# Layer 1's first batch prepared beside layer 0's last batch, and whole-number weights in two rounded halves

### What is the reference?

```python
def fake_quant_w(w):                       # whole numbers (wq - zp) times one step
    delta = (max(w) - min(w)) / 255
    zp = round(-min(w) / delta)
    wq = clip(round(w / delta) + zp, 0, 255)
    return w + stop_gradient((wq - zp) * delta - w)
x = layernorm(cross_attn0(x, ctx) + x) * gamma + beta
n = layernorm(x, ln1_g, ln1_b)
x = cross_attn(n, n, q1, k1, v1, o1, o1_b) + x        # softmax(q k / sqrt(16)) v
x = cross_attn(layernorm(x, ln2_g, ln2_b), ctx, q2, k2, v2, o2, o2_b) + x
x = geglu_ff(layernorm(x, ln3_g, ln3_b), ff1, ff1_b, ff2, ff2_b) + x
```

### What does the change do?

- The norm, the turns, the q and k projections, their three-way split and the stores of batch 0 of layer 1 are issued inside layer 0's last batch (heads 6 and 7 and the key and value stage), in buffers of their own. Only batch 0's value projections stay behind layer 0.
- The norm of batch 1 moves into the first places of layer 1, three parts to a place; the places of the side work move by a few tiles.
- The weights q1, k1, v1, q2, k2, v2 and ff1 are kept as whole numbers in fp32r; their steps go into the scale of the read out of PSUM, into q, or into ff2. The normed input is split into a high and a low fp32r half: ScalarE writes the high one, VectorE makes the low one with two instructions. A projection is four fp32r matmuls instead of two f32 ones.
- The key and value tiles of layer 0 take three matmuls instead of five.
- One buffer of values (`vc`) instead of two; ff1 is parked in four pieces.

```diff
-SELF_AT = {1: -12, 2: 0, 3: 12}
-EARLY = {"a.t0": 0, "a.t1": 0, "a.q0": 1, "a.q1": 2, "a.k0": 3, "a.k1": 4, "a.v0": 6, "a.v1": 7}
-CROSS_AT = {0: 25, 1: 42, 2: 60, 3: 74}
+SELF_AT = {2: 3, 3: 16}
+EARLY = {"a.t0": 3, "a.t1": 4, "a.q0": 6, "a.q1": 7, "a.k0": 8, "a.k1": 9, "a.v0": 10, "a.v1": 11}
+CROSS_AT = {0: 30, 1: 46, 2: 62, 3: 78}
...
+NORM_AT = {}
+for b in range(1, NB):
+    for n in range(2 * NORM_PARTS + 1):
+        NORM_AT.setdefault(n // 3 if b == 1 else SELF_AT[b] + n, []).append((b, n))
...
             def project(key, w, col):
 
                 o = begin_side(key)
-                wait_turned(key[0], key[1][0])
+                pe.wait_ge(s["x_lo"], TURN_INDEX[key[0], key[1][0] + ".t1"] + 1)
                 for k in range(2):
-                    mm = pe.matmul(bank(o), w[:, k, span(col, P)], xt1[:, k, :], start=(k == 0), stop=(k == 1))
+                    for part, x in enumerate((xhiA, xloA) if early(key) else (xhi, xlo)):
+                        mm = pe.matmul(bank(o), w(k, span(col, P)), x[:, k, :], start=(k + part == 0),
+                                       stop=(k + part == 2))
...
+            def turned_low(key):
...
+                dve.wait_ge(s["x_hi"], n + 1)
...
+                dve.tensor_scalar(xt[:], ps[:, SIDE_AT[key], :], lng[:, 2 * st, k:k + 1], lng[:, 2 * st + 1, k:k + 1],
+                                  ALU.mult, ALU.add).then_inc(side_free[SIDE_AT[key]], 1)
+                wait_side_free(dve, key)
+                dve.tensor_tensor(lo[:, k, :], xt[:], hi[:, k, :].bitcast(F32), ALU.subtract).then_inc(s["x_lo"], 1)
...
             # TensorE, layer 0's value tile
-                        pe.matmul(o, cA_hi[:, key], wvA_hi[:], start=True, stop=False)
-                        pe.matmul(o, cA_lo[:, key], wvA_hi[:], start=False, stop=False)
-                        pe.matmul(o, cA_hi[:, key], wvA_lo[:], start=False, stop=False)
-                        pe.matmul(o, cB2[:, key], wvB2[:], start=False, stop=False)
-                        pe.matmul(o, cB2[:, key], wvB_lo[:], start=False, stop=True).then_inc(s["v_mm"], 1)
+                        pe.matmul(o, cA_hi[:, key], wvA[:], start=True, stop=False)
+                        pe.matmul(o, cA_lo[:, key], wvA[:], start=False, stop=False)
+                        pe.matmul(o, cB2[:, key], wvB2[:], start=False, stop=True).then_inc(s["v_mm"], 1)
...
             # VectorE, layer 0's last batch, at step k of head h
+                    n = {(H0 - 2, 1): 0, (H0 - 2, 2): 1, (H0 - 2, 11): 2, (H0 - 2, 12): 3, (H0 - 1, 0): 4, (H0 - 1, 1): 5,
+                         (H0 - 1, 2): 6, (H0 - 1, 3): 7, (H0 - 1, 4): 8}.get((h, k))
+                    if n is not None and n <= NORM_PARTS:
+                        first_norm(0, n)
+                    elif n is not None:
+                        norm(0, "a", n - NORM_PARTS - 1)
+                    if (h, k) == (H0 - 1, 8):
+                        turned_low((0, "a.t0"))
+                        turned_low((0, "a.t1"))
+                    if (h, k) == (H0 - 1, 11):
+                        rest((0, "a.q0"))
...
             # TensorE, layer 0's last batch
+                        if last and not following:
+                            for name in {6: ("a.t0", "a.t1"), 9: ("a.q0",)}.get(k, ()):
+                                side((0, name))
...
+                    if last and pos == V_FIRST + LOOP_TILES - 1:
+                        pe.wait_ge(s["rec_done"], NB * H0 + 1)
+                        side((0, "a.q1"))
+                        side((0, "a.k0"))
...
+                if last:
+                    side((0, "a.k1"))
...
             pe.wait_ge(s["b_open"], 1)
-            for key in side_at(BEFORE):
-                side(key)
...
+            for name in ("a.v0", "a.v1"):
+                side((0, name))
...
             # VectorE, layer 1
             dve.wait_ge(s["b_open"], 1)
-            for part in range(NORM_PARTS + 1):
-                first_norm(0, part)
-            for part in range(NORM_PARTS):
-                norm(0, "a", part)
-            rest((0, "a.q0"))
...
-            low((0, "a.k1"))
-            for part in range(NORM_PARTS + 1):
-                first_norm(1, part)
-            for part in range(NORM_PARTS):
-                norm(1, "a", part)
             for n in range(chunks_of(0)):
                 chunk_maximum1(0, n)
```

More of the change, by code:

```diff
@@ L124 @@
 SPLITS = [key for key in SIDE if key[1][2] in "qkx"]
+TURNS = [key for key in SIDE if key[1][2] == "t"]
+TURN_INDEX = {key: n for n, key in enumerate(TURNS)}
 SPLIT_INDEX = {key: n for n, key in enumerate(SPLITS)}
@@ L129, with early, stage_use @@
 STG = 3
+NORM_AT = {}
+for b in range(1, NB):
+    for n in range(2 * NORM_PARTS + 1):
+        NORM_AT.setdefault(n // 3 if b == 1 else SELF_AT[b] + n, []).append((b, n))
+def early(key):
+    return key[0] == 0 and key[1][0] == "a"
+def stage_use(n):
+    return n // 2 + 1 if n < 4 else (n - 4) // STG + 1
 DEN_AT, REC_AT, MULT_AT = {}, {}, {}
@@ L281, in program, with flat, scale, stage @@
         st_stored = [sem(f"st_stored{i}") for i in range(STG)]
+        sa_stored = [sem(f"sa_stored{i}") for i in range(2)]
         qs_loaded = [sem(f"qs_loaded{i}") for i in range(QSLOTS)]
         block = ctx.enter_context(nc.Block())
[L285 to L289, removed]
+        def flat(w):
+            return w[:].rearrange("p k n -> p (k n)")
+        weights = [*(flat(raw) for raw, _ in squares), flat(ro[0]), flat(ro[1]),
+                   rk[:, 0, :], rk[0:DB, 1, :], rv[:, 0, :], rv[0:DB, 1, :], *(raw[:] for raw, _ in ff1), flat(w2)]
+        STEP = (0, 1, 2, 3, 4, 5, 6, 6, 8, 8, 15, 15, 15, 15, 14)
+        STEP_FF1 = 15
+        steps = {**{i: flat(w) for i, (_, w) in enumerate(squares)}, **{i: weights[i] for i in range(6, 10)},
+                 **{10 + i: w[:] for i, (_, w) in enumerate(ff1)}}
+        def scale(c):
+            return qd[:, 0, c:c + 1]
+        def stage(n):
+            return stgA[n % 2] if n < 4 else stg[(n - 4) % STG]
+        def stored(n):
+            return sa_stored[n % 2] if n < 4 else st_stored[(n - 4) % STG]
+        def remainder(n):
+            return xt1A if n < 4 else sr[n % 2]
+        def score_scale(key):
+            return fold[:, 0:1] if key[1][0] == "a" else fold[:, 1:2]
         def span(s0, n):
@@ L384, in _, with store_stack @@
             load_a(1)
-            def layer0_batch(b, first, last):
+            def store_stack(key):
+                b, name = key
+                n, i = SPLIT_INDEX[key], int(name[3])
+                dst = {"q": stack_q, "k": stack_k, "x": stack_x}[name[2]][b, 2 * i:2 * i + 2]
+                sp.wait_ge(s["lo_done"], n + 1)
+                for r0, rn, s0, sn in KRUNS if name[2] == "k" else QRUNS:
+                    for r in range(rn):
+                        sp.dma_start(dst[:, :, r0 + r].rearrange("g h d n -> (g h) d n"), stage(n)[:, s0 + r % sn, :]) \
+                          .then_inc(stored(n), 16)
+            def layer0_batch(b, first, last):
+                if last:
+                    sp.wait_ge(s["ctx_hi"], 3 * NB)
+                    sp.wait_ge(s["ctx_lo"], 2 * NB)
+                    sp.wait_ge(s["ctx_mask"], NB)
+                    sp.wait_ge(s["keys_ready"], 3 * NB)
+                    sp.wait_ge(s["xr_stored"], 16 + 16)
+                    sp.dma_start(xr0[:], residual[0]).then_inc(s["xr_back0"], 16)
                 for h in range(2, H0):
@@ L429, in store_values @@
                     sp.dma_start(vdst[:, span(k0, kn), :], vst[:, span(k0, kn), :]).then_inc(s["vx_stored"], 16)
+                if last:
+                    sp.wait_ge(s["norm_ready"], 1)
+                    sp.dma_start(residual[0], xr0[:]).then_inc(s["xr0_stored"], 16)
+                    store_stack((0, "a.q0"))
                 store_values(0, V_FIRST)
@@ L439, in layer0_batch @@
                             sp.dma_start(dst[:, r0 + r], stk[i][:, s0 + r % sn, :]).then_inc(s[stored], 16)
+                if last:
+                    store_stack((0, "a.q1"))
                 store_values(V_FIRST, KT - V_FIRST)
+                if last:
+                    store_stack((0, "a.k0"))
+                    store_stack((0, "a.k1"))
                 sp.wait_ge(s["xr_ready"], b + 1 + 1)
@@ L460, in _ @@
             sp.sem_inc(s["b_open"], 1)
[L463 to L475, removed]
             def stacks_stored(b, names):
@@ L502, in load_values @@
                     return
[L503 to L507, removed]
+                sp.dma_start(vc[:], values_x[batch_of(u)][:, :, span(G * DH1 * (u % NG), G * DH1)]) \
+                  .then_inc(s["vc_loaded"], 16)
             load_queries(0)
@@ L511, in _ @@
             load_key_heads(1, range(G))
+            sp.wait_ge(s["xr0_stored"], 16)
+            for b in range(NB):
+                sp.dma_start(xres[b][:], residual[b]).then_inc(s[f"xr_back{b}"], 16)
             load_queries(2)
             load_key_heads(2, range(2))
```

(222 more changed lines are left out.)

554 lines of the change are left out of this document (220 added, 334 removed).

### What does the profiler show before the change?

The page is one execution under the profiler, slowest core; times in us unless marked ns, Lnnn a source line. Parts: engine busy times, 40 slices in busy tenths (PEclk is TensorE's granted clock), DMA queues, the critical chain, the costliest instruction groups (busy, mean ns, idle before and its releaser), DMA issues.

```text
span 2962.4 us, 36484 instructions
## 1 busy us (share of the span) xinstructions
PE 2708.0 (91%) x12260; PEld 1639.9 (55%) x12260; DVE 2073.6 (70%) x3779; ACT 1286.6 (43%) x2304; POOL 339.4 (11%) x208
## 2 busy tenths in 40 slices
PE   3798998999989999999998488889999999999898
PEld 3576877887778777777777223323323233233225
DVE  3799876788768887678883676777777567566532
ACT  0132333333333333333333156663576656656661
POOL 2799001000020000100000100011001000000000
PEclk7799999999999999999999599998999999999999
DMA  8000403001020010200003424332233113113100
GB/s 260 7 15 4 143 12 115 4 7 40 11 99 20 7 40 11 93 26 7 4 1 108 142 78 113 108 105 56 60 78 79 32 32 86 32 32 78 24 14 17
DMA packets 126586, 162.97 MB, mean 55 GB/s; under 512 B 39880, under 2 KB 101068, under 8 KB 124624
## 3 DMA queue, kind: packets, MB, share of 16 engines
q1 hardware_dynamic: 125936, 160.64, 19.0%
q0 software_dynamic: 512, 0.53, 0.1%
HBM read 104.51 MB, written 60.56 MB: 56 GB/s over the span
## 4 chain that ended last, share of the span: by engine, by line
PE 78%; DVE 13%; issue 3%; ACT 2%; SPq 2%; DMA 2%; DVEq 0%; POOL 0%; ACTq 0%; POOLq 0%
PE ps L1080 9%; PE ps L1054 7%; PE ps L1096 7%; PE ps L969 5%; PE ps L852 3%; DVE nmp L1631 3%; PE ps L853 3%; PE ps L854 3%; PE ps L837 3%; PE ps L856 3%; PE ps L855 3%; PE ps L841 3%; PE ps L838 3%; PE ps L839 3%; PE ps L840 3%; PE ps L806 3%
## 5 line engine op out<-in xcount | busy, mean ns | idle before, releaser
L1283 ACT ACTIVATE pe<-ps 128x512 f32<-128x512 f32 x1088 | 583.0, 601 | 315.0 <-PE ps L1096 312.5
L1631 DVE TENSOR_REDUCE nmp<-ps 128x1 f32<-128x401 f32 x1024 | 510.6, 567 | 266.0 <-PE ps L1054 265.6
L1156 ACT ACTIVATE pt<-ps 128x512 f32<-128x512 f32 x416 | 248.7, 598 | 883.3 <-PE ps L841 823.7
L1054 PE MATMUL ps<-ks,qs 96*128 96x401 bf16 (+1 forms) x1280 | 425.3, 362 | 60.2 <-DMA ks<-stack_k 18.3
L1096 PE MATMUL ps<-qs,ks 104*128 104x512 bf16 x1088 | 410.8, 391 | 39.3 <-ACT pe L1283 37.5
L1441 DVE TENSOR_TENSOR acc<-acc,pt 128x512 f32<-128x512 f32 x384 | 276.1, 719 | 203.1 <-ACT ph L1157 195.8
L1054 PEld LDWEIGHTS ps<-ks,qs 96*128 96x128 bf16 x1280 | 126.1, 99 | 363.2 <-DVE nmp L1631 198.2
L1443 DVE TENSOR_TENSOR pl<-pt,ph 128x512 fp32r<-128x512 f32 x416 | 301.5, 725 | 0.0
L1383 DVE TENSOR_REDUCE nmp<-ps 128x1 f32<-128x402 f32 x512 | 271.7, 569 | 26.7 <-PE ps L782 26.3
L1096 PEld LDWEIGHTS ps<-qs,ks 104*128 104x128 bf16 x1088 | 105.0, 98 | 267.7 <-ACT pe L1283 165.7
L1157 ACT ACTIVATE ph<-ps 128x512 fp32r<-128x512 f32 x416 | 246.7, 593 | 0.0
(11 more groups left out here) (223 smaller groups left out, 4109.7 us busy)
## 6 DMA issues: line engine op xcount, KB each, us to landing
ks<-stack_kx SPq DMA_DIRECT2D x64, 364.0 KB, 5.6
stack_kx<-stk SPq DMA_DIRECT2D x48, 416.0 KB
abuf<-scr_a SPq DMA_DIRECT2D x32, 256.0 KB, 2.7
rB<-rden_d SPq DMA_DIRECT2D x32, 256.0 KB, 4.6
ks<-stack_k SPq DMA_DIRECT2D x64, 112.0 KB, 3.7
vc<-values_x SPq DMA_DIRECT2D x16, 416.0 KB, 9.8
stack_q<-stg SPq DMA_DIRECT2D x48, 128.0 KB
stack_k<-stg SPq DMA_DIRECT2D x48, 128.0 KB
```

The costliest lines, as they stand in the source:

```text
L1054: pe.matmul(bank(CHUNK_BANKS[slot % CHUNK_DEPTH], kn), qs[0:MROW, u % QSLOTS, i, span(P * q, P)], ks[0:MROW, key_slot(u, i), span(k0, kn)] ...
L1283: sc.activation(pe1[:, n % 8, :], ps[:, SCORE_BANKS[n % SCORE_DEPTH], :], ACT.Exp, scale=DH1 ** -0.5) \
L1631: dve.tensor_reduce(dst, ps[:, o, 0:m], AX.X, ALU.max, negate=True).then_inc(s["c_free"], 1)
```

### What were the times without the change?

| | |
|---|---|
| time, median of 3 (lowest, highest) | 2961.36 us (2957.69, 2962.91) |
| profiled execution, its span | 2964.2 us, 2962.4 us |
| TensorE busy | 2708.0 us (91%) |
| VectorE busy | 2073.6 us (70%) |
| ScalarE busy | 1286.6 us (43%) |
| GpSimd busy | 339.4 us (11%) |
| the chain that ended last, by engine | PE 78%, DVE 13%, issue 3%, ACT 2%, DMA 2% |

### What was predicted before the run?

TensorE was taken to nearly set the pace in feed-forward, sharing the lead with VectorE's maxima in self-attention. Gains of 28 (opening), 50 (projections) and 8 (key and value stages) sum to 86 us, giving 2875 us, likeliest 2838 to 2920.

### Faster or slower?

The kernel now needs 0.95% more time.

The kernel became slower: 2990.55 us (2981.77 to 2998.89, 5 runs) against 2962.91 us (2957.69 to 2969.52, 5 runs) of the kernel before. The ratio is 1.0095, with a 95% interval of 1.0077 to 1.0113. The profiled execution spans 2997.2 us and so lies at the upper end of these times.

A forecast was written before the change was run, and what follows sets the result against it.

The forecast's parts named there:

- The strongest other side: Units of layer 1: VectorE paces every unit and moved places make units wait for stacks, about 2980 us; slower 0.03.
- The opening: Start of layer 1, last residual store to first score matmul: batch 0's stacks ready early, net about 28 us gained.
- The projections: Layer 1: four fp32r matmuls replace an f32 projection's four records, 0.95 us saved each, about 90 remain, 50 us net.
- The key and value stages of layer 0: Layer 0's key and value tiles: two of five matmuls go, but PSUM reads come to bound them, 8 us gained.

### Why was the prediction wrong?

The prediction said 2875 us, 86 us faster; measured were 2990.55 us against 2962.91, so 28 us slower.

**The main cause has no term in the sum.** The change also moves SyncE's loads of the unit after next from a unit's first tile to its fourth, and the stack stores ahead of the loads. SyncE issues in the order of its program, and a stack store waits there for a split of a few tiles later and then takes 3.6 us to issue its six DMAs. So queries and keys arrive when the next unit already needs them. In self-attention, where a unit has four tiles and took about 17 to 27 us, units grew to as much as 33. With only these loads put back to the first tile (unit 2's apart) the kernel took 2940.4 us (ratio to the kernel before 0.9945); with the loads also ahead of the stores of their place 2910.24 us (ratio 0.9844). Against 1.0095 for the change as it stands that is 2.5%, or 74 us of 2957.4. The same move of the loads, alone, made the kernel before 42 us slower (ratio 1.0143). The step of the prediction that failed is that it put SyncE's order of issue at nothing: its sum has terms for TensorE and VectorE and none for that queue, though the diff as a whole holds the move (the lines of it printed above do not).

**The strongest other side was half seen.** The prediction named, at about 2980 us, units that wait for their stacks, but gave it 3 in 100 and as causes VectorE and the moved places. The symptom and the size were right and the causes wrong in the main: over units 8 to 11 VectorE got 8.6 us more work while the stretch grew by 41.7 us, and with the queue's order mended the same VectorE work fits into 80.9 us instead of 113.7. What the moved places cost by waits is smaller: with the queue mended one wait of 9.9 us for queries is left in unit 3 and one of 7.6 us for keys in unit 6.

**The opening: the mechanism held, one term was mis-sized.** Forecast were 48 us off the 74 between the last residual store and the first scores, less 8 us for a longer last batch of layer 0, so 40; with 14 us of norm in the first units this is 26, where the prediction wrote 28. Measured from the residual add of layer 0's third batch to unit 0: 429.8 us before, 402.7 after, so 27 us. From the last residual store's issue to the row maxima of unit 0 the path shrank from 72.7 to 21.1 us, even more than foreseen. But the last batch grew by 21 us (355.8 us from its predecessor's residual add to its own, now 376.9), not 8, and SyncE issued the store 4.8 us behind that add instead of 1.3. Of the 21 us, 8 lie in layer 0's heads, where the norm, the turns and the first projection were put (328.2 us to the first value tile, before 319.9). The other 13 lie behind (48.7 us from there to the add, before 35.9), and SyncE's queue had a part in them too. The fourth split reuses the buffer of the second, whose store was issued only behind the twelve stores of the key stacks, from 1614.15 us. ScalarE and then VectorE waited for it, and the residual add stands behind that split on VectorE (the changed kernel, 1600 to 1640 us):

```profile
DVE xt1A L1595 <- ACT stgA L1244: 28.8, 2, 28.6
ACT stgA L1244 <- DMA stack_q<-stgA: 27.9, 1, 27.9
```

TensorE had its part of the add ready at 1626.8 us, 6 us before VectorE began it. With the four stack stores of batch 0 on GpSimd's queue ScalarE's wait was 13.4 us and the 48.7 us became 43.1; there the add waited for TensorE.

**The projections: the right mechanism, sized a little high.** Forecast were 50 us net, from 0.95 us for each of about 90 projections less what other engines hide. With the loads mended, units 20 to 31 and the tail, which hold all 64 feed-forward projections, gave 25.7 + 13.2 = 39 us, so about 0.6 us each, not 0.95. TensorE stops being the only limit: in the tail its busy time fell by 18.3 us (110.84 to 92.54), which is 0.76 for each of its 24 projections, the tail only by 13.2. In self-attention nothing shows: units 0 to 13 stay 19 us longer than before even with the loads mended, where the norm of batch 1 was forecast at 14; 12 of the 19 lie in units 2 and 3, where batch 1's key projections and stacks, the end of batch 2's norm and its turns now are; unit 3 holds the wait of 9.9 us for batch 1's queries, which are stored only in unit 2. Units 8 and 9 are 10 us longer and others shorter; why was not tested.

**The key and value stages of layer 0 gave nothing in the loop.** Forecast were 8 us for three matmuls instead of five. The first batch's residual add came 4.9 us earlier (508.9 to 504.0 us), but the next two batches kept their length: 376.5 and 376.0 us before, 375.9 and 375.9 after. The value tiles did get faster: in the second batch they start 0.36 us apart instead of 0.60, although the read of one out of PSUM, now with a scale, went from 383 to 474 ns. The view of the value tile has it (ns least, median, most), the kernel before first:

```profile
L1182 ACT ACTIVATE vst<-ps x52: 364/383/386, 452.5 to 1595.8; 128x256 f32<-128x256 f32 x52
```

```profile
L1385 ACT ACTIVATE vst<-ps,qd x52: 456/474/502, 449.6 to 1601.6; 128x256 f32<-128x256 f32 x52
```

At the key tiles TensorE lost this again: from the first to the last value tile, with the key tiles between them, the second batch took 17.6 us, before 14.5. In the changed kernel a VectorE step of the key tiles, which takes 0.57 us by its median, took 4.03 us beside an instruction of GpSimd, and TensorE stood waiting for the step behind it (second batch; start us, us, idle before in brackets):

```profile
833.99 5.71 POOL L678 TENSOR_SCALAR cBm<-rawB 1x1601 fp32r<-1x1601 int32 x1 [359.48 <-PE ps L1161]
834.60 4.03 DVE L1799 TENSOR_TENSOR stk<-kr,stk 128x402 bf16<-128x402 f32 x1
839.16 0.58 PE L1153 MATMUL ps<-wvA,cA_hi 128*128 128x256 f32 x1 [3.81 <-DVE kr L1807]
```

In the kernel before, VectorE's step at 841.9 us took 4.03 us beside GpSimd as well, but TensorE had issued its last key matmul at 840.2 us. From the first value tile to the residual add the second batch took 54.4 us, before 55.0. Whether the batch would be shorter without that wait was not tested.

With the queue mended, the profiled times add up: 36.1 us off by unit 0, 25.7 and 13.2 off in the units from 20 on and in the tail, less 19.2 and 1.4 given back in the units between, so 54.4 us. The timed ratio, 0.9844 of 2957.4 us, gives 46 us; the profiled execution of the kernel before, at 2964.2 us, was 7 us longer than that median. So the change without the move of the loads is worth 46 to 54 us, against the 86 us forecast. The single buffer of values and the parking of ff1 in pieces were not tested by themselves.

### What carries over to other kernels?

When work moves earlier or later, read the program of the engine that issues the DMAs as closely as the others: a load's time is set by every wait and every store that stands ahead of it in that queue, not by the tile at which it is written. Ask of each prefetch what its queue does before it, and keep loads that a later unit needs ahead of stores that wait for this unit's results. Here the mark of it was waits on the busiest engine that name loads (49.8 and 26.1 us), with SPq grown from 2% to 5% of the chain.

### What was not expected of the hardware?

- Issuing was a cost of its own: six stack stores took SyncE 3.6 us (0.6 us each), and the twelve `stack_kx` stores near layer 0's end 20.7 us.
- A VectorE subtraction of the key tiles with a median of 0.57 us took 4.02 to 4.04 us in each of the first three batches of the changed kernel, each time 0.6 us after GpSimd had begun an instruction of 5.7 us; why is not shown.
- ScalarE's copy of a 128x256 f32 tile out of PSUM took 383 ns as a plain copy and 474 ns with a per-partition scale.
- TensorE's granted clock followed the waits: 0.82 over units 8 to 11 where it stood waiting (busy 77.39 of 113.7 us), 0.96 with the queue mended (69.36 of 80.9 us for as many matmuls) and 1.00 in the kernel before (66.23 of 72.0 us). 1.00 stands for 2.4 GHz and the dips are to 1.2 GHz, so the late loads were paid for a second time, with 8 us of slower matmuls over these four units.
